# Pass 1 of a cross-attention kernel: ScalarE writes the keys twice, GpSimd subtracts their low parts, and score copies have four places

## The chip, the cores and the metric

One core of one Trainium2 chip runs the whole program. The metric is the time of one execution on the device, in microseconds (us), as the median of several runs. The core has five engines that run side by side and meet at semaphores: TensorE (PE; its weight loads are PEld), VectorE (DVE), ScalarE (ACT), GpSimd (POOL) and SyncE (SP), whose queue starts the transfers.

## What is computed

A block of a Perceiver: cross-attention of 2 x 512 queries over 2 x 8192 context rows, then a self-attention with a tanh gate, then a quantised feed-forward layer. The change touches only the first part:

```
q = layernorm(x) @ Wq.T + bq          # (2, 512, 512), 16 heads of 32
k = ctx @ Wk.T + bk                   # (2, 8192, 512)
v = ctx @ Wv.T + bv                   # (2, 8192, 512)
attn = softmax(q . k * SCALE)         # per head, over the 8192 rows
x = x + (attn . v) @ Wo.T + bo
```

The kernel does this in two passes over the context. Pass 1 projects keys and values, stores them in HBM, and finds for each head and query block the largest score, so that pass 2 can take the exponential with a fixed shift.

## The kernel before

Pass 1 is `project_context`. The context is cut into 32 chunks of 512 rows (16 for each of two batches). Each float32 operand is held as a high part, rounded to the matmul's format, and a low part, the rest; a product is three matmuls (high x high, high x low, low x high).

**A chunk on TensorE.** The scores of chunk c and the projections of chunk c+1 are woven together. A chunk has 16 steps (`CYCLES`, variable y). In each step TensorE makes two score tiles, n = 2y and 2y+1, of 128 x 1024 in PSUM (two matmuls each), and then 4 matmuls (y even) or 5 (y odd) of the next chunk's projections. A projection unit is 9 matmuls, so two steps: a key unit in steps y % 4 = 0, 1, a value unit in steps 2, 3. There is one PSUM tile for keys (`p_ps[0]`) and one for values (`p_ps[1]`), and three places for score tiles (`s_ps`), given out in turn by `SLOTS`:

```
BY_ACT = [n % PAIRS == 0 or n // PAIRS % TPS == TPS - 1 for n in range(NS)]
SLOTS = [n % 3 for n in range(2 * NS - 1)] + [1]
```

So a tile waits until the tile three before it has been emptied; only the last tile of each second chunk takes place 1 again, which tile 29 of that chunk held, two tiles before, and tile 1 of the next chunk takes the same place.

**Who empties a score tile.** `BY_ACT` says it: ScalarE copies each even tile, and the odd one too where y % 4 = 3, as bf16 into `copied` (20 tiles a chunk, in pairs, two places for pairs). VectorE reduces the other 12 straight from PSUM (`reduce_scores`, L480), and folds each copied pair into a running maximum `top` with one bf16 instruction (`merge`, L489, 10 a chunk).

**Who empties a projection.** ScalarE's `evacuate` writes the rounded keys `kh` with their bias (L371) and the values `vs` (L375). It stands after the copies of steps y % 2 = 0: keys in steps y % 4 = 2, values in steps y % 4 = 0. VectorE then reads the same PSUM tile again, subtracts `kh`, and writes the low keys `kl` (`low_keys`, L474, four a chunk, in steps y % 4 = 3). The next key unit may begin on TensorE when `kl_done` says that this is done.

**GpSimd** splits the context of the chunk after next: three pieces for the high part (L120), three for the low part (L125), the low ones each behind a chosen merge (`QUIET`). **SyncE** stores a chunk's `kh` and `kl` once the four low keys are made, then its values, then loads the context four chunks ahead.

After the 16 chunks of a batch VectorE folds `top` (`fold`). All orders are written out by hand, engine by engine; nothing is scheduled by a program. Before pass 1, in `project_queries`, ScalarE evacuates each query tile twice in the same form (L233 whole, L234 rounded).

Of the kernel before, what the change touches and what calls it, by code (L numbers as in the profile page):

```python
# [75 lines left out]
class ContextParts:  # L76
# [40 lines left out]
    def high_piece(self, pool, s, k, one):  # L117
        to, full = self.parts[0][:, s, k, :], self.cx[:, s, k, :]

        piece = pool.tensor_tensor(to, full, one.broadcast_to(full.shape), ALU.mult) if k == 0 else pool.tensor_copy(to, full)  # L120
        piece.then_inc(self.high_split, 1)

    def low_piece(self, pool, c, s, k):
# [114 lines left out]
def project_context(nc, ident, context, bkT, kh_d, kl_d, v_d, shift_h_d, shift_l_d):  # L238
# [7 lines left out]
    with ExitStack() as ctx:  # L246
# [8 lines left out]

        SLOTS = [n % 3 for n in range(2 * NS - 1)] + [1]
        MERGES = NA // 2
        QUIET = (1, 3, 4)
        bk = m.sb("bk", [P, G])
        one = m.sb("one", [P, 1])  # L260
        kh = m.sb("kh", [P, 2, G, CH], F32R)
        kl = m.sb("kl", [P, 2, G, CH], F32R)
        vs = m.sb("vs", [P, 2, G, TPC, P])
        copied = m.sb("copied", [P, 2, 2, 2 * CH], BF16)
        top = m.sb("top", [P, MERGES, 2, 2 * CH], BF16)
        direct = m.sb("direct", [P, 2, ND, 2])
        top_direct = m.sb("top_direct", [P, ND, 2])
# [18 lines left out]
        NPROD = 2 * G * KC * len(PASSES)  # L286
        UNIT = KC * len(PASSES)

        COPY_CREDIT, REDUCE_CREDIT, MERGE_CREDIT, V_CREDIT, KL_CREDIT = 4, 4, 2, 2, 1

        def by_act(n):

# [17 lines left out]
        with nc.Block() as block:  # L310
# [29 lines left out]
            @block.gpsimd  # L340
            def _(pool):
                pool.memset(one[:, :], 1.0).then_inc(one_set, 1)
                pool.wait_ge(one_set, 1)
                with pool.Fori(0, B * NCH // 2 - 1) as i:
                    for s in range(2):

                        pool.wait_ge(v_done, (i * 2 + (s + 1)) * TPC)
                        pool.wait_ge(context.loaded[s], (i + 2) * 16)
                        pool.wait_ge(merged, (i * 2 + s) * MERGES + MERGE_CREDIT)
                        for k in range(KC):  # L350
                            context.high_piece(pool, s, k, one[:, :])
                        for k in range(KC):
                            pool.wait_ge(merged, (i * 2 + s) * MERGES + (QUIET[k] + 1 + MERGE_CREDIT))
                            context.low_piece(pool, i * 2 + (s + 2), s, k)

            @block.scalar
            def _(act):

                act.sem_inc(s_copied, COPY_CREDIT)
                act.sem_inc(v_copied, V_CREDIT)  # L360

                def evacuate(i, s, u):

                    c = i * 2 + s
                    if u == 0:
                        act.wait_ge(k_stored[s], i * 32)
                        act.wait_ge(v_stored[s], i * 16)
                    t = u // 2
                    if u % 2 == 0:
                        act.wait_ge(k_done, c * G + (t + 1))  # L370
                        act.activation(kh[:, s, t, :], p_ps[0][:, :], ACT.Identity,  # L371
                                       bias=bk[:, t:t + 1]).then_inc(k_copied, 1)
                    else:
                        act.wait_ge(v_done, c * TPC + (t + 1))
                        act.activation(vs[:, s, :, t, :], p_ps[1][:, :].rearrange("p (g d) -> p g d", g=G),  # L375
                                       ACT.Copy).then_inc(v_copied, 1)

                def copy_scores(c, s, n):
                    a = by_act(n)
                    act.wait_ge(s_done, c * NS + (n + 1))  # L380
                    if a % 2 == 0:
                        act.wait_ge(merged, c * MERGES + (a // 2 - 1 + MERGE_CREDIT))
                    act.activation(copied[:, a // 2 % 2, a % 2, :], s_ps[SLOTS[s * NS + n]][:, :, :].rearrange("p e k -> p (e k)"),  # L383
                                   ACT.Copy).then_inc(s_copied, 1)

                act.wait_ge(bk_loaded, 16)
                for u in range(2 * G - 1):
                    evacuate(0, 0, u)
                for b in range(B):
                    def chunk(i, s, left, cb):  # L390
                        c = i * 2 + s
                        for y in range(CYCLES):
                            for n in (2 * y, 2 * y + 1):
                                if BY_ACT[n]:
                                    copy_scores(c, s, n)
                            if y == 0:
                                evacuate(i, s, 2 * G - 1)
                            elif y % 2 == 0 and exists(left, 1):
                                evacuate(i + s, 1 - s, y // 2 - 1)

                    every_chunk(act, b, chunk, 2)

            @block.tensor
            def _(pe):
                def products(c, s, n):

                    u, r = divmod(n, UNIT)
                    k, (wp, cp) = r // len(PASSES), PASSES[r % len(PASSES)]
                    if n == 0:
                        pe.wait_ge(low_split, (c + 1) * KC)  # L410
                    t = u // 2
                    first, final = r == 0, r == UNIT - 1
                    if u % 2 == 0:
                        if first:
                            pe.wait_ge(kl_done, c * G + (t + KL_CREDIT))
                        last = pe.matmul(p_ps[0][:, :], wk[wp][:, k, t * P:(t + 1) * P], cxp[cp][:, s, k, :],  # L416
                                         start=first, stop=final)
                        done = k_done
                    else:
                        if first:  # L420
                            pe.wait_ge(v_copied, c * TPC + (t + V_CREDIT))
                        last = pe.matmul(p_ps[1][:, :], cxp[cp][:, s, k, t * P:(t + 1) * P], wv[wp][:, k, :],  # L422
                                         start=first, stop=final)
                        done = v_done
                    if final:
                        last.then_inc(done, 1)
# [37 lines left out]
            def _(dve):  # L464
                dve.sem_inc(s_reduced, REDUCE_CREDIT)
                dve.sem_inc(merged, MERGE_CREDIT)
                dve.sem_inc(kl_done, KL_CREDIT)

                def low_keys(i, s, u):
                    c = i * 2 + s  # L470
                    if u == 0:
                        dve.wait_ge(k_stored[s], i * 32)
                    dve.wait_ge(k_copied, c * G + (u + 1))
                    dve.scalar_tensor_tensor(out=kl[:, s, u, :], in0=p_ps[0][:, :], scalar=bk[:, u:u + 1],  # L474
                                             in1=kh[:, s, u, :].bitcast(F32), op0=ALU.add, op1=ALU.subtract).then_inc(kl_done, 1)

                def reduce_scores(c, s, n):
                    d = n - by_act(n)
                    dve.wait_ge(s_done, c * NS + (n + 1))
                    dve.tensor_reduce(direct[:, s, d, :], s_ps[SLOTS[s * NS + n]][:, :, :], AX.X, ALU.max).then_inc(s_reduced, 1)  # L480

                def merge(c, k, fresh):
                    dve.wait_ge(s_copied, c * NA + (2 * k + 2 + COPY_CREDIT))
                    unit, to = copied[:, k % 2, :, :], top[:, k, :, :]
                    if fresh:
                        dve.tensor_copy(to, unit).then_inc(merged, 1)
                    else:
                        dve.wait_ge(merged, (c - 1) * MERGES + (k + 1 + MERGE_CREDIT))
                        dve.tensor_tensor(to, unit, to, ALU.max).then_inc(merged, 1)  # L489
# [30 lines left out]
                    dve.tensor_copy(mx_rows[:, b * NH * TPS:(b + 1) * NH * TPS].rearrange("p (h e q) -> p h e q", e=2, q=TPS),  # L520
                                    mx[:, b, :, :, :, :].rearrange("p g r q e -> p (g r) e q")).then_inc(mx_turned, 1)

                dve.wait_ge(bk_loaded, 16)
                for u in range(G):
                    low_keys(0, 0, u)
                for b in range(B):
                    def chunk(i, s, left, cb):
                        c = i * 2 + s
                        ready = 0
                        for y in range(CYCLES):  # L530
                            for n in (2 * y, 2 * y + 1):
                                if not BY_ACT[n]:
                                    reduce_scores(c, s, n)
                            while 2 * ready + 2 <= by_act(2 * y):
                                merge(c, ready, cb == 0)
                                ready += 1
                            if y % 4 == 3 and exists(left, 1):
                                low_keys(i + s, 1 - s, y // 4)
                            if y % 8 == 3:

                                merge(c, ready, cb == 0)
                                ready += 1
                        merge_direct(c, s, cb == 0)
                        while ready < MERGES:
                            merge(c, ready, cb == 0)
                            ready += 1

                    every_chunk(dve, b, chunk, 2, 2)
                    fold(b)
                dve.wait_ge(row_done, 1)  # L550
                dve.tensor_scalar(shift[:, :], s_ps[0][:, 0, 0:P], -1.0, None, ALU.mult).then_inc(negated, 1)
# [1182 lines left out]
```

## Time and profile before

| | us |
|---|---|
| median of 3 runs (2634.07 to 2637.72) | 2634.85 |
| the profiled execution | 2638.16 |
| its span, first to last instruction | 2636.4 |
| TensorE busy | 2379.9 (90%) |
| VectorE busy | 2240.7 (85%) |
| ScalarE busy | 2026.6 (77%) |
| GpSimd busy | 302.1 (11%) |
| first to last score matmul of pass 1 | 77.2 to 996.1 |

How to read the rows further down. A row of windows has: window, length, busy us (and instructions) of PE, PEld, DVE, ACT, POOL, the granted TensorE clock as a share of full speed, the DMA share and GB/s. A row of groups has: line, engine, operation, out<-in, shapes, count | busy us, mean ns of one | idle time of the engine just before them, and what ended it. A row of the timeline has: start in us, length in us, engine, line, operation, out<-in, shapes, count, and in brackets the idle time ahead and what ended it. Neighbours of one form are merged into a row, whose length goes from the first start to the last end. Starts are closer than lengths, since instructions of an engine overlap at their ends. Names: `c_sps` score tiles, `c_copied` copies, `c_top` running maximum, `c_direct` results of the reduces, `c_pps` projections, `c_kh` and `c_kl` keys.

### The profile page before, as it was taken

The numbers are of one execution on the slowest core, as the hardware profiler recorded it, in microseconds if no ns is written. First come the engines' busy times: TensorE is split into PE (matmuls) and PEld (weight loads), VectorE is DVE, ScalarE is ACT, GpSimd is POOL, SyncE is SP. The second block draws the span as 40 slices with busy tenths as digits, with TensorE's granted clock in tenths as the row PEclk, the third lists the DMA queues.
The fourth block names the chain that finished last, engine by engine and source line by source line (L and its number), as shares of the span: only waits on it lengthen the run. The fifth ranks groups of instructions, "written<-read, shape, count | busy, mean of one in ns | idle before, by whom it ended". The sixth has DMA issues, their size and how long they took to land. (4 is left out here: it accounts for less than half of the span.)

```text
span 2636.4 us, 37545 instructions
## 1 busy us (share of the span) xinstructions
PE 2379.9 (90%) x12102; PEld 1168.1 (44%) x12105; DVE 2240.7 (85%) x1747; ACT 2026.6 (77%) x2255; POOL 302.1 (11%) x296
## 2 busy tenths in 40 slices
PE   6999999979999985999999999999999985939695
PEld 3655555545555542333333333333333323833272
DVE  3799999999999997999999999999999985170486
ACT  3788888868888884999989898988888861448276
POOL 1122222231221204000000000000000001001000
PEclk9999999989999986999999999999999997969898
DMA  4343343333433425898888887878787751057000
GB/s 183 120 157 129 132 151 136 132 111 129 167 119 131 153 99 127 211 211 192 183 198 193 199 192 192 196 188 181 186 180 183 170 127 48 1 172 167 1 1 32
DMA packets 219653, 381.01 MB, mean 145 GB/s; under 512 B 22688, under 2 KB 121248, under 8 KB 210336
## 3 DMA queue, kind: packets, MB, share of 16 engines
q1 hardware_dynamic: 207024, 304.48, 39.1%
q0 software_dynamic: 9216, 67.11, 13.8%
q10 hardware_dynamic: 3328, 8.39, 0.9%
q8 instruction: 40, 0.66, 0.1%
q14 instruction: 45, 0.37, 0.1%
HBM read 197.32 MB, written 115.47 MB: 119 GB/s over the span
## 5 line engine op out<-in xcount | busy, mean ns | idle before, releaser
L819 ACT ACTIVATE a_pr<-a_sps 128x1024 f32<-128x1024 f32 x1024 | 989.0, 1023 | 147.1 <-PE a_sps L726 101.3
L866 DVE TENSOR_TENSOR a_total<-a_pr,a_total 128x2048 f32<-128x2048 f32 x440 | 1014.1, 2305 | 56.4 <-ACT a_pr L819 5.3
L383 ACT ACTIVATE c_copied<-c_sps 128x1024 bf16<-128x1024 f32 x640 | 634.8, 1024 | 161.7 <-PE c_sps L442 147.9
L726 PE MATMUL a_sps<-a_qs,a_ks 98*128 98x512 f32 x2048 | 615.7, 422 | 35.0 <-ACT a_pr L819 21.2
L726 PEld LDWEIGHTS a_sps<-a_qs,a_ks 98*128 98x128 f32 x2048 | 346.0, 188 | 513.5 <-ACT a_pr L819 449.8
L739 PE MATMUL a_ops<-a_pr,a_v 128*32 128x512 f32 x4096 | 546.3, 605 | 0.9 <-DMA a_v<-values 0.8
L480 DVE TENSOR_REDUCE c_direct<-c_sps 128x2 f32<-128x1024 f32 x384 | 460.2, 1219 | 22.8 <-PE c_sps L442 22.3
L489 DVE TENSOR_TENSOR c_top<-c_copied,c_top 128x2048 bf16<-128x2048 bf16 x300 | 364.8, 1217 | 0.7 <-ACT c_copied L383 0.7
L416 PE MATMUL c_pps<-context_parts,context_wk 128*128 128x512 f32 x1152 | 335.5, 418 | 20.2 <-DVE c_kl L474 14.0
L422 PE MATMUL c_pps<-context_wv,context_parts 128*128 128x512 f32 x1152 | 336.3, 419 | 0.0
L442 PE MATMUL c_sps<-c_kh,context_qh 32*128 32x512 f32 x2048 | 292.4, 503 | 28.3 <-DVE c_direct L480 24.9
L416 PEld LDWEIGHTS c_pps<-context_parts,context_wk 128*128 128x128 f32 x1152 | 198.0, 189 | 114.4 <-issue 51.2
L422 PEld LDWEIGHTS c_pps<-context_wv,context_parts 128*128 128x128 f32 x1152 | 198.6, 189 | 90.7 <-issue 61.1
L442 PEld LDWEIGHTS c_sps<-c_kh,context_qh 32*128 32x128 f32 x2048 | 120.5, 184 | 223.2 <-issue 152.3
L706 POOL DMA_DIRECT2D a_last_total<-a_pr x64 | 52.8, 826 | 1052.0 <-ACT a_pr L819 1035.1
L739 PEld LDWEIGHTS a_ops<-a_pr,a_v 128*32 128x32 f32 x4096 | 80.6, 108 | 190.2 <-issue 185.8
L125 POOL TENSOR_TENSOR context_parts<-context_cx,context_parts 128x512 fp32r<-128x512 f32 x90 | 115.4, 1282 | 326.1 <-DVE c_top L489 298.6
L474 DVE SCALAR_TENSOR_TENSOR c_kl<-c_pps,c_bk,c_kh 128x512 fp32r<-128x512 f32 x128 | 95.4, 745 | 19.8 <-ACT c_kh L371 19.8
L371 ACT ACTIVATE c_kh<-c_pps,c_bk 128x512 fp32r<-128x512 f32 x128 | 87.3, 682 | 13.5 <-PE c_pps L416 13.5
L1405 ACT ACTIVATE r_res<-r_s,r_bias 128x1024 f32<-128x1024 f32 x64 | 68.1, 1111 | 22.0 <-PE r_s L1370 21.9
L375 ACT ACTIVATE c_vs<-c_pps 128x512 f32<-128x512 f32 x128 | 75.9, 593 | 4.7 <-PE c_pps L422 4.7
L120 POOL TENSOR_TENSOR context_parts<-context_cx,c_one 128x512 fp32r<-128x512 f32 x30 | 36.6, 1219 | 358.6 <-DVE c_top L489 316.0
(197 smaller groups left out, 1353.0 us busy)
## 6 DMA issues: line engine op xcount, KB each, us to landing
a_ks<-keys_high SPq DMA_DIRECT2D x512, 128.0 KB, 3.7
a_last_total<-a_pr POOLq DMA_DIRECT2D x64, 1024.0 KB, 8.1
keys_high<-c_kh SPq DMA_DIRECT2D x32, 1024.0 KB, 4.4
keys_low<-c_kl SPq DMA_DIRECT2D x32, 1024.0 KB, 6.7
values<-c_vs SPq DMA_DIRECT2D x32, 1024.0 KB, 8.0
a_ks<-keys_low SPq DMA_DIRECT2D x256, 128.0 KB, 3.8
a_v<-values SPq DMA_DIRECT2D x128, 256.0 KB, 6.1
context_cx<-in_context SPq DMA_DIRECT2D x32, 768.0 KB, 4.2
```

The costliest lines, as they stand in the source:

```text
L125: pool.tensor_tensor(self.parts[1][:, s, k, :], self.cx[:, s, k, :], self.parts[0][:, s, k, :].bitcast(F32), ALU.subtract).then_inc(self.l ...
L383: act.activation(copied[:, a // 2 % 2, a % 2, :], s_ps[SLOTS[s * NS + n]][:, :, :].rearrange("p e k -> p (e k)"), ACT.Copy).then_inc(s_cop ...
L416: last = pe.matmul(p_ps[0][:, :], wk[wp][:, k, t * P:(t + 1) * P], cxp[cp][:, s, k, :], start=first, stop=final)
L422: last = pe.matmul(p_ps[1][:, :], cxp[cp][:, s, k, t * P:(t + 1) * P], wv[wp][:, k, :], start=first, stop=final)
L442: last = pe.matmul(s_ps[SLOTS[s * NS + n]][:, e, :], qh[rows, b * G + g, q * P:(q + 1) * P], kh[rows, s, g, :], start=True, stop=True)
L474: dve.scalar_tensor_tensor(out=kl[:, s, u, :], in0=p_ps[0][:, :], scalar=bk[:, u:u + 1], in1=kh[:, s, u, :].bitcast(F32), op0=ALU.add, op1 ...
L480: dve.tensor_reduce(direct[:, s, d, :], s_ps[SLOTS[s * NS + n]][:, :, :], AX.X, ALU.max).then_inc(s_reduced, 1)
L489: dve.tensor_tensor(to, unit, to, ALU.max).then_inc(merged, 1)
L726: last = pe.matmul(s_ps[SLOTS[u]][:, e, :], ks[:, s, j, t * P:(t + 1) * P], qs[:, r, j, :], start=True, stop=True)
L739: last = pe.matmul(o_ps[rows, :], v[:, s, t, rows], pr[:, place(u), e, :], start=opens, stop=False, skip_group_check=True)
L819: act.activation(pr[:, place(u), :, :], s_ps[SLOTS[u]][:, :, :], ACT.Exp).then_inc(exp_done, 1)
L866: dve.tensor_tensor(to, unit, to, ALU.add).then_inc(summed, 2)
```

## The change

- ScalarE evacuates each key tile twice from PSUM, once as `kh` and then, in the very next instruction, whole in float32 into a new buffer `kf` with four places. Only the second one signals `k_copied`, and it first waits for the place in `kf`.
- VectorE's four `low_keys` a chunk are gone. GpSimd makes `kl` as `kf - kh` in SBUF, four a chunk, each placed behind a chosen merge.
- TensorE's next key unit waits for `k_copied` instead of `kl_done`.
- `copied` has four places for pairs instead of two, and ScalarE waits for merges that much later.
- The last merge of a chunk, with the small merge of the direct results, moves into step 1 of the next chunk (`close`).
- All three high pieces are multiplications by one (before, two were copies), and GpSimd's waits for merges are set anew.

ScalarE, inside pass 1, from a key eviction to the next value eviction. Before:

```order
L371 ACTIVATE c_kh<-c_pps,c_bk 128x512 [waits c_k_done]
L380 REGISTER_ALU
L383 ACTIVATE c_copied<-c_sps 128x1024 [waits c_s_done]
L380 REGISTER_ALU
L382 REGISTER_ALU [waits c_s_done]
L383 ACTIVATE c_copied<-c_sps 128x1024 [waits c_merged]
L380 REGISTER_ALU
L383 ACTIVATE c_copied<-c_sps 128x1024 [waits c_s_done]
L375 ACTIVATE c_vs<-c_pps 128x4x128 [waits c_v_done]
```

and the same stretch of ScalarE in the changed kernel:

```order
L400 ACTIVATE c_kh<-c_pps,c_bk 128x512 [waits c_k_done]
L402 ACTIVATE c_kf<-c_pps,c_bk 128x512 [waits c_kl_done]
L410 REGISTER_ALU
L413 ACTIVATE c_copied<-c_sps 128x1024 [waits c_s_done]
L410 REGISTER_ALU
L412 REGISTER_ALU [waits c_s_done]
L413 ACTIVATE c_copied<-c_sps 128x1024 [waits c_merged]
L410 REGISTER_ALU
L413 ACTIVATE c_copied<-c_sps 128x1024 [waits c_s_done]
L405 ACTIVATE c_vs<-c_pps 128x4x128 [waits c_v_done]
```

The second eviction stands between the first one and the three score copies that follow it.

VectorE, the second half of chunk 1. Before:

```order
L480 TENSOR_REDUCE c_direct<-c_sps 128x2 [waits c_s_done] x2
L489 TENSOR_TENSOR c_top<-c_copied,c_top 128x2048 [waits c_merged,c_s_copied]
L474 SCALAR_TENSOR_TENSOR c_kl<-c_pps,c_bk,c_kh 128x512 [waits c_k_copied]
L489 TENSOR_TENSOR c_top<-c_copied,c_top 128x2048 [waits c_merged,c_s_copied]
L480 TENSOR_REDUCE c_direct<-c_sps 128x2 [waits c_s_done] x2
L489 TENSOR_TENSOR c_top<-c_copied,c_top 128x2048 [waits c_merged,c_s_copied]
```

and in the changed kernel:

```order
L501 TENSOR_REDUCE c_direct<-c_sps 128x2 [waits c_s_done] x2
L510 TENSOR_TENSOR c_top<-c_copied,c_top 128x2048 [waits c_merged,c_s_copied] x2
L501 TENSOR_REDUCE c_direct<-c_sps 128x2 [waits c_s_done] x2
L510 TENSOR_TENSOR c_top<-c_copied,c_top 128x2048 [waits c_merged,c_s_copied]
L501 TENSOR_REDUCE c_direct<-c_sps 128x2 [waits c_s_done]
```

The low keys between the merges are gone; two merges stand next to each other.

The core of the diff (GpSimd, ScalarE, TensorE, VectorE in this order):

```diff
+                def low_keys(c, s, u):
+                    pool.wait_ge(k_copied, c * G + (u + 1))
+                    pool.tensor_tensor(kl[:, s, u, :], kf[:, u, :], kh[:, s, u, :].bitcast(F32), ALU.subtract).then_inc(kl_done, 1)
+                def behind(c, k):
+                    pool.wait_ge(merged, c * MERGES + (k + 1 + MERGE_CREDIT))
...
+                        c = i * 2 + s
+                        behind(c, -2)
+                        low_keys(c, s, G - 1)
+                        pool.wait_ge(v_done, (c + 1) * TPC)
                         pool.wait_ge(context.loaded[s], (i + 2) * 16)
+                        context.high_piece(pool, s, 0, one[:, :])
+                        behind(c, -1)
+                        context.high_piece(pool, s, 1, one[:, :])
+                        behind(c, 1)
+                        context.high_piece(pool, s, 2, one[:, :])
+                        low_keys(c + 1, 1 - s, 0)
+                        behind(c, 2)
+                        context.low_piece(pool, c + 2, s, 0)
+                        behind(c, 3)
+                        context.low_piece(pool, c + 2, s, 1)
+                        behind(c, 4)
+                        low_keys(c + 1, 1 - s, 1)
+                        context.low_piece(pool, c + 2, s, 2)
+                        behind(c, 6)
+                        low_keys(c + 1, 1 - s, 2)
...
                         act.wait_ge(k_done, c * G + (t + 1))
-                        act.activation(kh[:, s, t, :], p_ps[0][:, :], ACT.Identity,
-                                       bias=bk[:, t:t + 1]).then_inc(k_copied, 1)
+                        act.activation(kh[:, s, t, :], p_ps[0][:, :], ACT.Identity, bias=bk[:, t:t + 1])
+                        act.wait_ge(kl_done, c * G + (t + 1 - G + KL_CREDIT))
+                        act.activation(kf[:, t, :], p_ps[0][:, :], ACT.Identity, bias=bk[:, t:t + 1]).then_inc(k_copied, 1)
...
-                        if first:
-                            pe.wait_ge(kl_done, c * G + (t + KL_CREDIT))
+                        if first and not (isinstance(c, int) and c == t == 0):
+                            pe.wait_ge(k_copied, c * G + t)
...
+                            if y == 1 and cb != 0:
+                                close(c - 1, 1 - s, cb == 1)
+
+                            while 2 * ready + 2 <= by_act(2 * y + 2 if y % 8 == 3 else 2 * y):
+                                merge(c, s, ready, cb == 0)
                                 ready += 1
-                            if y % 4 == 3 and exists(left, 1):
-                                low_keys(i + s, 1 - s, y // 4)
```

## Rows read from the trace of the kernel before

**Rows 1.** Windows: busy time of each engine in two stretches of pass 1.

```profile
100.00:500.00 400.00, 390.82 (x1924) 224.86 (x1922) 392.20 (x381) 336.73 (x395) 84.01 (x84) 1.00 0.38 138
563.00:948.00 385.00, 376.24 (x1850) 216.50 (x1847) 376.41 (x367) 324.25 (x381) 78.07 (x79) 1.00 0.38 136
```

**Rows 2.** Groups of instructions between 100 and 500 us.

```profile
L383 ACT ACTIVATE c_copied<-c_sps 128x1024 bf16<-128x1024 f32 x282 | 279.8, 1024 | 63.3 <-PE c_sps L442 58.9
...
L474 DVE SCALAR_TENSOR_TENSOR c_kl<-c_pps,c_bk,c_kh 128x512 fp32r<-128x512 f32 x56 | 41.7, 745 | 0.0
...
L375 ACT ACTIVATE c_vs<-c_pps 128x512 f32<-128x512 f32 x56 | 33.2, 593 | 0.0
```

**Rows 3.** Timeline of ScalarE in chunk 18, and two chunks later.

```profile
620.64 0.68 ACT L371 ACTIVATE c_kh<-c_pps,c_bk 128x512 fp32r<-128x512 f32 x1
621.21 2.94 ACT L383 ACTIVATE c_copied<-c_sps 128x1024 bf16<-128x1024 f32 x3
...
626.53 1.02 ACT L383 ACTIVATE c_copied<-c_sps 128x1024 bf16<-128x1024 f32 x1 [0.74 <-PE c_sps L442]
627.45 0.68 ACT L371 ACTIVATE c_kh<-c_pps,c_bk 128x512 fp32r<-128x512 f32 x1
628.17 2.87 ACT L383 ACTIVATE c_copied<-c_sps 128x1024 bf16<-128x1024 f32 x3
...
677.40 0.68 ACT L371 ACTIVATE c_kh<-c_pps,c_bk 128x512 fp32r<-128x512 f32 x1
```

**Rows 4.** Timeline of TensorE over the same four steps.

```profile
623.02 1.18 PE L416 MATMUL c_pps<-context_parts,context_wk 128*128 128x512 f32 x4
624.14 0.57 PE L442 MATMUL c_sps<-c_kh,context_qh 32*128 32x512 f32 x4
624.64 1.41 PE L416 MATMUL c_pps<-context_parts,context_wk 128*128 128x512 f32 x5
625.98 0.51 PE L442 MATMUL c_sps<-c_kh,context_qh 32*128 32x512 f32 x4
626.42 1.20 PE L422 MATMUL c_pps<-context_wv,context_parts 128*128 128x512 f32 x4
...
630.22 1.21 PE L416 MATMUL c_pps<-context_parts,context_wk 128*128 128x512 f32 x4 [0.31 <-DVE c_kl L474]
```

**Rows 5.** Timeline of ScalarE before pass 1: a query tile evacuated twice.

```profile
27.93 0.69 ACT L233 ACTIVATE q_qf<-q_qps,q_bqs 128x512 f32<-128x512 f32 x1 [2.90 <-PE q_qps L217]
28.52 0.68 ACT L234 ACTIVATE context_qh<-q_qps,q_bqs 128x512 fp32r<-128x512 f32 x1
```

**Rows 6.** Timeline at the end of chunk 19: TensorE, and a reduce of VectorE.

```profile
656.54 0.50 PE L442 MATMUL c_sps<-c_kh,context_qh 32*128 32x512 f32 x2 [0.37 <-DVE c_direct L480]
656.97 0.50 PE L422 MATMUL c_pps<-context_wv,context_parts 128*128 128x512 f32 x1
...
655.27 1.22 DVE L480 TENSOR_REDUCE c_direct<-c_sps 128x2 f32<-128x1024 f32 x1
```

**Rows 7.** Groups of GpSimd over the whole run, shapes kept apart.

```profile
L125 POOL TENSOR_TENSOR context_parts<-context_cx,context_parts 128x512 fp32r<-128x512 f32 x90 | 115.4, 1282 | 326.1 <-DVE c_top L489 298.6 <-DVE c_top L486 27.5
...
L970 POOL TENSOR_TENSOR all_x<-all_x,o_bias 128x512 f32<-128x512 f32 x8 | 22.5, 2846 | 11.8 <-DMA o_bias<-in_bo 11.8
L970 POOL TENSOR_TENSOR all_x<-all_x,p_bias 128x512 f32<-128x512 f32 x8 | 10.0, 1282 | 17.6 <-DMA p_bias<-in_b_o 17.6
```

**Rows 8.** Timeline of GpSimd and VectorE around one low piece of the context.

```profile
638.08 1.28 POOL L125 TENSOR_TENSOR context_parts<-context_cx,context_parts 128x512 fp32r<-128x512 f32 x1 [4.40 <-DVE c_top L489]
...
637.82 2.35 DVE L480 TENSOR_REDUCE c_direct<-c_sps 128x2 f32<-128x1024 f32 x2
640.09 1.22 DVE L489 TENSOR_TENSOR c_top<-c_copied,c_top 128x2048 bf16<-128x2048 bf16 x1
```

**Rows 9.** VectorE's additions at 1033 to 1056 us, then at 1056 to 1100.

```profile
L866 DVE TENSOR_TENSOR a_total<-a_pr,a_total 128x2048 f32<-128x2048 f32 x7 | 21.9, 3129 | 2.4 <-ACT a_pr L819 1.6
...
L866 DVE TENSOR_TENSOR a_total<-a_pr,a_total 128x2048 f32<-128x2048 f32 x19 | 44.4, 2338 | 2.5
```

More of the change, by code:

```diff
@@ L118, in high_piece @@
         to, full = self.parts[0][:, s, k, :], self.cx[:, s, k, :]
-        piece = pool.tensor_tensor(to, full, one.broadcast_to(full.shape), ALU.mult) if k == 0 else pool.tensor_copy(to, full)
+        piece = pool.tensor_tensor(to, full, one.broadcast_to(full.shape), ALU.mult)
         piece.then_inc(self.high_split, 1)
@@ L262, in project_context @@
         kl = m.sb("kl", [P, 2, G, CH], F32R)
+        kf = m.sb("kf", [P, G, CH])
         vs = m.sb("vs", [P, 2, G, TPC, P])
-        copied = m.sb("copied", [P, 2, 2, 2 * CH], BF16)
+        NCOPIED = 4
+        copied = m.sb("copied", [P, NCOPIED, 2, 2 * CH], BF16)
         top = m.sb("top", [P, MERGES, 2, 2 * CH], BF16)
@@ L287, in project_context @@
         UNIT = KC * len(PASSES)
-        COPY_CREDIT, REDUCE_CREDIT, MERGE_CREDIT, V_CREDIT, KL_CREDIT = 4, 4, 2, 2, 1
+        COPY_CREDIT, REDUCE_CREDIT, MERGE_CREDIT, V_CREDIT, KL_CREDIT = 4, 4, NCOPIED, 2, G
         def by_act(n):
@@ L343, in _ @@
                 pool.wait_ge(one_set, 1)
+                pool.sem_inc(kl_done, KL_CREDIT)
+                def low_keys(c, s, u):
[3 more added lines that the diff above has]
+                    pool.wait_ge(merged, c * MERGES + (k + 1 + MERGE_CREDIT))
+                for u in range(G - 1):
+                    low_keys(0, 0, u)
                 with pool.Fori(0, B * NCH // 2 - 1) as i:
                     for s in range(2):
-                        pool.wait_ge(v_done, (i * 2 + (s + 1)) * TPC)
+                        c = i * 2 + s
+                        behind(c, -2)
+                        low_keys(c, s, G - 1)
+                        pool.wait_ge(v_done, (c + 1) * TPC)
                         pool.wait_ge(context.loaded[s], (i + 2) * 16)
[L349 to L354, printed above, removed]
+                        context.high_piece(pool, s, 0, one[:, :])
[13 more added lines that the diff above has]
+                        low_keys(c + 1, 1 - s, 2)
+                c = B * NCH - 2
+                low_keys(c, 0, G - 1)
+                for u in range(G):
+                    low_keys(c + 1, 1, u)
             @block.scalar
@@ L381, in copy_scores @@
                     if a % 2 == 0:
-                        act.wait_ge(merged, c * MERGES + (a // 2 - 1 + MERGE_CREDIT))
-                    act.activation(copied[:, a // 2 % 2, a % 2, :], s_ps[SLOTS[s * NS + n]][:, :, :].rearrange("p e k -> p (e k)"),
+                        act.wait_ge(merged, c * MERGES + (a // 2 + 1 - NCOPIED + MERGE_CREDIT))
+                    act.activation(copied[:, (s * MERGES + a // 2) % NCOPIED, a % 2, :], s_ps[SLOTS[s * NS + n]][:, :, :].rearrange("p e k -> p (e k)"),
                                    ACT.Copy).then_inc(s_copied, 1)
@@ L466, in _ @@
                 dve.sem_inc(merged, MERGE_CREDIT)
[L467 to L475, printed above, removed]
                 def reduce_scores(c, s, n):
@@ L480, in reduce_scores, with merge @@
                     dve.tensor_reduce(direct[:, s, d, :], s_ps[SLOTS[s * NS + n]][:, :, :], AX.X, ALU.max).then_inc(s_reduced, 1)
-                def merge(c, k, fresh):
+                def merge(c, s, k, fresh):
                     dve.wait_ge(s_copied, c * NA + (2 * k + 2 + COPY_CREDIT))
-                    unit, to = copied[:, k % 2, :, :], top[:, k, :, :]
+                    unit, to = copied[:, (s * MERGES + k) % NCOPIED, :, :], top[:, k, :, :]
                     if fresh:
@@ L521, in fold, with close @@
                                     mx[:, b, :, :, :, :].rearrange("p g r q e -> p (g r) e q")).then_inc(mx_turned, 1)
-                dve.wait_ge(bk_loaded, 16)
-                for u in range(G):
-                    low_keys(0, 0, u)
                 for b in range(B):
+                    def close(c, s, fresh):
+                        merge(c, s, MERGES - 1, fresh)
+                        merge_direct(c, s, fresh)
                     def chunk(i, s, left, cb):
@@ L533, in chunk @@
                                     reduce_scores(c, s, n)
-                            while 2 * ready + 2 <= by_act(2 * y):
-                                merge(c, ready, cb == 0)
+                            if y == 1 and cb != 0:
+                                close(c - 1, 1 - s, cb == 1)
+                            while 2 * ready + 2 <= by_act(2 * y + 2 if y % 8 == 3 else 2 * y):
+                                merge(c, s, ready, cb == 0)
                                 ready += 1
-                            if y % 4 == 3 and exists(left, 1):
-                                low_keys(i + s, 1 - s, y // 4)
[L539 to L546, printed above, removed]
+                        assert ready == MERGES - 1
                     every_chunk(dve, b, chunk, 2, 2)
+                    close((b + 1) * NCH - 1, 1, False)
                     fold(b)
```

1 line of the change is left out of this document (removed).

## The prediction

> **What bounds the kernel now.** I read first how busy the engines are in two undisturbed stretches of pass 1, the only stage that the change touches: in 400 us VectorE works 392, TensorE 391, ScalarE 337 and GpSimd 84, at a granted clock of 1.00 [rows 1]. So VectorE and TensorE are both nearly full, and ScalarE looks as if it had a sixth of its time to spare. Then the groups of pass 1: VectorE's low keys cost 41.7 of these 400 us, and ScalarE's score copies had 63.3 us of idle time ahead of them, 58.9 of it waiting for score matmuls [rows 2]. Last the order in time. The same key eviction comes at 620.64 and, two chunks on, at 677.40 [rows 3]: a chunk takes 56.76 / 2 = **28.38 us**. VectorE's share of that is 392.2/400 x 28.38 = 27.8 us, which is why it sets the pace today. Its grip shows on TensorE twice: a key projection starts 0.31 us late because the low keys have not yet left its one PSUM place (at 630.22 [rows 4]), and in an odd chunk the last score tile waits 0.37 us for a reduce [rows 6].
>
> I call one of the sixteen turns of a chunk a step, and of four steps in a row A, B, C, D (y % 4 = 0, 1, 2, 3). TensorE does two score tiles a step, then 4 projection matmuls (A, C) or 5 (B, D). The tiles take turns in three PSUM places, so a tile starts when the tile three before it has been emptied. ScalarE's order is: C one copy, **key eviction**; D two copies; A one copy, value eviction; B one copy.
>
> **The change, part by part.**
>
> *VectorE loses the low keys*: four a chunk, 41.7 us per 400, so 41.7/400 x 28.38 = 3.0 us a chunk [rows 2]. That leaves 27.8 - 3.0 = 24.9 us. TensorE no longer waits for them; it waits for the second key eviction instead, which would end at 627.45 + 0.59 + 0.69 = 628.73 where it now waits until 630.22 [rows 3 to 5].
>
> *ScalarE gains a second eviction per key*, 4 a chunk. The nearest rows are the two evictions of one PSUM tile in the query stage, of the same form: 0.69 us long, the second starting 27.93 -> 28.52 = 0.59 us after the first [rows 5]. Bounds: 0.69 if nothing overlapped; 0.48 if it ran like a value eviction (mean 593 ns [rows 2], less the 0.11 us by which neighbours on ScalarE overlap: 0.68 long, next start after 0.57 [rows 3]). I take 0.59, the same operation. ScalarE's own sum grows from 336.7/400 x 28.38 = 23.9 to 26.3 us a chunk, still under 28.38. A sum alone would call it hidden.
>
> *But it lies on a loop between ScalarE and TensorE.* From the copy of one step C to that of the next:
> copy of C to high keys, 0.92 (626.53 -> 627.45 [rows 3]);
> high keys to whole keys, the new link, 0.59 [rows 5];
> whole keys to first copy of D, 0.57 (as 620.64 -> 621.21 [rows 3]);
> two starts further, to the copy of A: a run of three copies takes 2.87 and one 1.02, so 0.925 each, 1.85 [rows 3];
> that copy runs 1.02 and hands its place to TensorE after 0.05 (reduce ends 655.27 + 1.22 = 656.49, matmul starts 656.54 [rows 6]), 1.07;
> the odd tile of B, to the first projection, 0.43 (656.54 -> 656.97 [rows 6]);
> five projections to the tiles of C, 1.34 (624.64 -> 625.98 [rows 4]);
> tile of C to its copy, 0.55 (625.98 -> 626.53 [rows 4, 3]).
> The sum is 7.32 us for four steps, **29.28 us a chunk**. Without the new link it is 6.73, or 26.9 a chunk, which lies under the present 28.38: today the loop has slack, and the change uses more than all of it. ScalarE's idle time is no cover, since it falls at the step where ScalarE waits for tiles that TensorE could not start because of ScalarE.
>
> To this comes a place at every second boundary of chunks. The last tile of an odd chunk takes place 1, and tile 1 of the next chunk needs it back. There the loop goes over the second copy of D instead of the copy of A: 0.92 + 0.59 + 0.57 + 0.925 + 1.07 + 0.43, then four projections 1.12 (623.02 -> 624.14), the tiles of B 0.44 (625.98 -> 626.42), five projections 1.34 [rows 4], and 0.55: 7.96, which is 0.64 more than 7.32. Half of that per chunk is 0.32. The new period is 29.28 + 0.32 = **29.60 us**, 1.22 more than now.
>
> TensorE alone needs 8 x (0.43 + 1.12 + 0.44 + 1.34) = 26.6 us a chunk, so it follows the loop.
>
> *GpSimd gains four subtractions a chunk.* They have the form of its low parts, 1.28 us [rows 7], so it works some 12 us of 29.6. It doesn't set the pace by itself. What it may cost is VectorE time. Today's pieces lie beside reduces: the one at 638.08 ends at 639.36, and two reduces fill 637.82 to 640.09 [rows 8]. The new order gives two of the double windows (after merges 1 and 4) two pieces, of 2.3 to 2.6 us, and two single ones one piece of 1.28, beside reduces that start 1.13 apart; about six ends hang over a merge by 0.2 to 0.5 us, 2 us a chunk in all. 24.9 + 2 = 26.9 stays under 29.6: hidden by the wait of VectorE for scores.
> The row that bears on a full collision: eight GpSimd additions that ran beside VectorE additions took 2.85 us each, against 1.28 for the same shape elsewhere, and VectorE's took 3.13 instead of 2.34 [rows 7, 9]. The Trainium skill (SBUF — State Buffer, Who interferes with whom) says that a VectorE instruction with two SBUF inputs and a GpSimd instruction that reads SBUF exclude each other, and that whichever comes second waits for the other's end. The trace agrees that both sides pay, 0.79 us on VectorE and 1.57 us on GpSimd. By the rule's limit, a whole piece of 1.28 us for each of ten merges, VectorE's chunk would be 24.9 + 12.8 = 37.7 us; by the row it is the 32.8 us of rival 3 below.
>
> *Four places for copied pairs, and a chunk's last merge put into the next chunk*: they let merges lag. With the loop on the way to the end and VectorE with some 3 us to spare, they are worth nothing. *High parts by multiply for all three pieces*: GpSimd only, inside the 12 us. *The key store* on SyncE waits for the fourth low part, now made after merge 8 on GpSimd; value store and context load are queued behind it, some 2 us later than now, with a chunk of 29 us until their places are needed. Nothing.
>
> *Outside*: the first projections, the fold after chunk 15 and chunk 31 (without projections, so without key evictions) keep their length. So the loop counts for the 31 chunks 0 to 30: 31 x 1.22 = **+38 us**. The profiled execution took 2638.16 us with a span of 2636.4; against the median of 2634.85 the forecast is **2673 us**. With the bounds of the eviction (0.48 and 0.69) the period shifts by -0.44 and +0.40, so 2659 to 2685.
>
> **The rivals.**
>
> 1. *Faster*: the eviction falls into ScalarE's idle time after all, and TensorE's sum with the boundary rules, 26.6 + 0.3 = 26.9 us a chunk. 31 x -1.5 = -46, 2589 us. It decides where the added link is short: at (28.38 - 0.32 - 26.92)/4 = 0.28 us the loop equals today's period, and below it the kernel gains. For it: VectorE really is the fullest engine. Against: nothing follows an eviction of this size in less than 0.57 us [rows 3, 5]. 11 in 100.
> 2. *No change*: link and relief cancel at about 0.28 us, 2635 us. 5 in 100.
> 3. *Slower by far*: GpSimd's pieces and the merges collide in full. Ten pieces at 0.79 us make VectorE 24.9 + 7.9 = 32.8 us a chunk, more than the loop: 31 x 4.4 = +137, 2772 us. It decides from six full collisions a chunk (24.9 + 6 x 0.79 = 29.6). Against: pieces start behind merges and mostly face reduces. 8 in 100.
>
> **How the numbers follow.** 76 in 100 for the loop, 2673. The range 2640 to 2700 takes in its bounds, a link that is partly hidden below, and partial collisions above (each 0.5 us a chunk adds 15 us); it leaves out rival 1 and most of rival 3. About 0.2%, 5 us, is what a measurement can tell from no change. Slower 0.76 + 0.08 = 0.84, same 0.05, faster 0.11.
>
> **What would show it.** In the changed profile the same key eviction should come back after 59.2 us for two chunks. Whole keys should start 0.59 us after high keys; TensorE's longest waits in pass 1 should be score tiles waiting for ScalarE's copies, together 7.32 - 26.6/4 = 0.67 us in four steps; VectorE busy near 85 to 91% and TensorE near 93%, clock still 1.00. The forecast is wrong if the odd tile of B doesn't wait for the copy of A, or if whole keys start without holding back the copies of D; rival 3 if merges grow well past 1.22 us.

## The result, and the profile after

| | before | changed |
|---|---|---|
| median, us | 2636.28 | 2678.02 |
| lowest to highest, us | 2634.07 to 2642.45 | 2676.85 to 2678.73 |
| span of the profiled execution, us | 2636.4 | 2676.9 |

The ratio is 1.0155 with a 95% interval from 1.0143 to 1.0167: the change costs 42 us. The forecast was 2673 us, with a range of 2640 to 2700.

The first view again is the windows, of two undisturbed stretches of pass 1 in the changed kernel (columns as in [rows 1]).

```profile
100.00:500.00 400.00, 398.12 (x1836) 230.35 (x1834) 349.15 (x311) 342.89 (x433) 160.27 (x134) 1.00 0.37 134
590.00:975.00 385.00, 382.84 (x1770) 222.11 (x1768) 336.24 (x300) 330.21 (x416) 154.81 (x131) 1.00 0.35 129
```

VectorE is relieved: 349 of 400 us where it was 392. GpSimd nearly doubles. ScalarE grows by only 6 us in 400, although each chunk gives it four evictions more, because a stretch of 400 us now holds fewer chunks. TensorE seems busier than before, 398 instead of 391, and yet it does less: 1836 matmuls instead of 1924 [rows 1]. So the busy time of TensorE hides waits here, and the count of its instructions shows them.

All of the loss lies in pass 1. The answer for the line of the score matmuls, which gives their first and last start in us, reads in the changed kernel

```profile
L472 PE MATMUL c_sps<-c_kh,context_qh x2048: 489/497/792, 77.3 to 1036.2; 32*128 32x512 f32 x187
```

against 77.2 to 996.1 before: 958.9 - 918.9 = 40.0 us, of 40.5 us by which the spans differ.

The timeline of ScalarE over two groups of four steps, and the same key eviction two chunks on, answers to [rows 3]:

```profile
629.71 1.02 ACT L413 ACTIVATE c_copied<-c_sps 128x1024 bf16<-128x1024 f32 x1 [0.83 <-PE c_sps L472]
630.63 0.68 ACT L400 ACTIVATE c_kh<-c_pps,c_bk 128x512 fp32r<-128x512 f32 x1
631.20 0.69 ACT L402 ACTIVATE c_kf<-c_pps,c_bk 128x512 f32<-128x512 f32 x1
631.77 2.86 ACT L413 ACTIVATE c_copied<-c_sps 128x1024 bf16<-128x1024 f32 x3
634.48 0.64 ACT L405 ACTIVATE c_vs<-c_pps 128x512 f32<-128x512 f32 x1
635.03 1.02 ACT L413 ACTIVATE c_copied<-c_sps 128x1024 bf16<-128x1024 f32 x1
637.01 1.02 ACT L413 ACTIVATE c_copied<-c_sps 128x1024 bf16<-128x1024 f32 x1 [0.96 <-PE c_sps L472]
...
639.07 2.86 ACT L413 ACTIVATE c_copied<-c_sps 128x1024 bf16<-128x1024 f32 x3
...
644.37 1.02 ACT L413 ACTIVATE c_copied<-c_sps 128x1024 bf16<-128x1024 f32 x1 [1.04 <-PE c_sps L472]
...
680.99 1.02 ACT L413 ACTIVATE c_copied<-c_sps 128x1024 bf16<-128x1024 f32 x1 [0.96 <-PE c_sps L472]
...
689.01 1.02 ACT L413 ACTIVATE c_copied<-c_sps 128x1024 bf16<-128x1024 f32 x1 [0.84 <-PE c_sps L472]
689.93 0.68 ACT L400 ACTIVATE c_kh<-c_pps,c_bk 128x512 fp32r<-128x512 f32 x1
```

The copy of a step C comes back after 637.01 - 629.71 = 7.30 us, then after 7.36; the loop was put at 7.32. At the boundary behind an odd chunk it takes 689.01 - 680.99 = 8.02 us, where 7.96 was forecast. The whole eviction starts 0.57 us after the high one and the first copy of D 0.57 us after that. Two chunks take 689.93 - 630.63 = 59.30 us, so one takes 29.65 where 29.60 was forecast and 28.38 stood before. Note the idle time in front of the copy of C, 0.83 to 1.04 us: it is no shorter than in the kernel before (0.74 to 0.98; [rows 3] has one of 0.74), on an engine that now holds up the others.

What it holds up stands in the timeline of TensorE (as [rows 4]):

```profile
638.02 0.56 PE L472 MATMUL c_sps<-c_kh,context_qh 32*128 32x512 f32 x4
638.51 1.43 PE L452 MATMUL c_pps<-context_wv,context_parts 128*128 128x512 f32 x5
639.87 0.79 PE L472 MATMUL c_sps<-c_kh,context_qh 32*128 32x512 f32 x4
640.59 1.19 PE L446 MATMUL c_pps<-context_parts,context_wk 128*128 128x512 f32 x4
641.71 0.76 PE L472 MATMUL c_sps<-c_kh,context_qh 32*128 32x512 f32 x4
642.40 1.41 PE L446 MATMUL c_pps<-context_parts,context_wk 128*128 128x512 f32 x5
643.75 0.51 PE L472 MATMUL c_sps<-c_kh,context_qh 32*128 32x512 f32 x4
```

Four score matmuls that start together make a row of 0.51 us (643.75, as 625.98 in [rows 4]). After the key eviction the rows of steps A and B last 0.79 and 0.76: the odd tile starts some 0.27 us after the even one, since its place has not been emptied. In step B it waits for the copy of A: the three copies that start at 639.07 end at 641.93, and the odd tile starts 0.25 us after 641.71, at 641.96. No idle time is printed, because the first pair's modelled end reaches over the gap.

### The profile page after: what moved, and what is told of

Same layout as the page of the kernel before. It is cut to its first block and busy times, and to the rows that moved or that the text cites. A ratio compares the mean times of both kernels' runs of the same rounds, so it can differ in the third digit from the quotient of the medians.

```text
span 2676.9 us, 37782 instructions
## 1 busy us (share of the span) xinstructions
PE 2436.5 (91%) x12102; PEld 1203.6 (45%) x12105; DVE 2182.8 (82%) x1619; ACT 2077.1 (78%) x2383; POOL 490.4 (18%) x424
## 5 line engine op out<-in xcount | busy, mean ns | idle before, releaser
L510 DVE TENSOR_TENSOR c_top<-c_copied,c_top 128x2048 bf16<-128x2048 bf16 x300 | 380.5, 1269 | 34.3 <-ACT c_copied L413 33.8
L472 PE MATMUL c_sps<-c_kh,context_qh 32*128 32x512 f32 x2048 | 352.0, 503 | 27.3 <-DVE c_direct L501 24.7
L472 PEld LDWEIGHTS c_sps<-c_kh,context_qh 32*128 32x128 f32 x2048 | 156.0, 184 | 246.6 <-issue 146.2
L350 POOL TENSOR_TENSOR c_kl<-c_kf,c_kh 128x512 fp32r<-128x512 f32 x128 | 165.7, 1295 | 316.7 <-DVE c_top L510 256.2
L120 POOL TENSOR_TENSOR context_parts<-context_cx,c_one 128x512 fp32r<-128x512 f32 x90 | 99.8, 1109 | 184.2 <-DVE c_top L510 159.0
L402 ACT ACTIVATE c_kf<-c_pps,c_bk 128x512 f32<-128x512 f32 x128 | 88.4, 691 | 0.0
```

The lines of the kernel that those rows point to most:

```text
L350: pool.tensor_tensor(kl[:, s, u, :], kf[:, u, :], kh[:, s, u, :].bitcast(F32), ALU.subtract).then_inc(kl_done, 1)
L472: last = pe.matmul(s_ps[SLOTS[s * NS + n]][:, e, :], qh[rows, b * G + g, q * P:(q + 1) * P], kh[rows, s, g, :], start=True, stop=True)
```

## The experiments

Each kernel was timed against the kernel before; ratios are to it, with 95% intervals.

| kernel | median, us | ratio |
|---|---|---|
| changed kernel | 2678.02 | 1.0155 (1.0143 to 1.0167) |
| before, with the second eviction | 2678.67 | 1.0164 (1.0149 to 1.0180) |
| changed, without the whole eviction | 2625.24 | 0.9947 (0.9926 to 0.9968) |
| changed, with a third eviction | 2751.15 | 1.0442 (1.0426 to 1.0458) |
| changed, without GpSimd's subtractions | 2678.20 | 1.0148 (1.0127 to 1.0169) |
| before, with four places and the moved merge | 2662.80 | 1.0092 (1.0071 to 1.0114) |
| before, with four places alone | 2635.26 | 1.0001 (0.9991 to 1.0010) |
| rounding moved off the loop | 2626.21 | 0.9965 (0.9953 to 0.9977) |

### The second eviction alone, in the kernel before

```diff
-                        act.activation(kh[:, s, t, :], p_ps[0][:, :], ACT.Identity,
-                                       bias=bk[:, t:t + 1]).then_inc(k_copied, 1)
+                        act.activation(kh[:, s, t, :], p_ps[0][:, :], ACT.Identity, bias=bk[:, t:t + 1])
+                        act.activation(kf[:, t, :], p_ps[0][:, :], ACT.Identity, bias=bk[:, t:t + 1]).then_inc(k_copied, 1)
```

> The kernel before with the second, whole eviction of each key tile added on ScalarE behind the first, into a buffer that nobody reads; VectorE's low keys come after it, GpSimd does its old work. Theory (the loop between ScalarE and TensorE): the added link alone makes the chunk some 29.6 us, so 2670 to 2685 us, although VectorE still makes the low keys. Rival (what slows the changed kernel is GpSimd's new pieces or the moved merge): neither is here, so 2636 to 2645 us.

Measured 2678.67 us, the time of the changed kernel, with nothing of it but this instruction. The windows of this kernel:

```profile
100.00:500.00 400.00, 398.09 (x1836) 230.44 (x1834) 378.98 (x365) 342.91 (x432) 80.13 (x81) 1.00 0.37 134
```

TensorE makes the same 1836 matmuls in 400 us as in the changed kernel, while VectorE still carries the low keys (379 us, against 349) and GpSimd does its old work (80 us, against 160). VectorE's low keys start later here too, since they wait for the second eviction; but no wait of TensorE's matmuls for them is listed any more, where the kernel before had 6.6 us in 400 (its row stands further down). So the eviction suffices for the whole loss, and VectorE's relief, once this loop sets the pace, is worth nothing.

### The changed kernel without the whole eviction

```diff
-                        act.activation(kh[:, s, t, :], p_ps[0][:, :], ACT.Identity, bias=bk[:, t:t + 1])
-                        act.wait_ge(kl_done, c * G + (t + 1 - G + KL_CREDIT))
-                        act.activation(kf[:, t, :], p_ps[0][:, :], ACT.Identity, bias=bk[:, t:t + 1]).then_inc(k_copied, 1)
+                        act.activation(kh[:, s, t, :], p_ps[0][:, :], ACT.Identity, bias=bk[:, t:t + 1]).then_inc(k_copied, 1)
...
+                pool.memset(kf[:, :, :], 0.0).then_inc(one_set, 1)
```

> The changed kernel without the whole eviction: GpSimd subtracts from a buffer that is set to zero once, so the low keys are wrong; all else stays. Theory: the loop falls from 7.32 to 6.73 us for four steps, below the present pace, and what is left is the relief of VectorE. TensorE's own sum and the waits at chunk ends give 27.0 to 28.1 us a chunk, so 2590 to 2630 us, in any case below the kernel before. Rival (collisions of GpSimd and VectorE): all pieces are still there, so it stays at 2670 to 2680 us.

Measured 2625.24 us: 52.8 less than the changed kernel, 12.4 less than the kernel before in the same comparison (2637.64). All of GpSimd's pieces, the four places and the moved merge are in it, so they are not what costs. The other half of the reading is how small the relief of VectorE is: its low keys are gone, 3.0 us a chunk on the fullest engine, and that gives 12.4 / 31 = 0.4 us a chunk. It is about what TensorE's matmuls had waited for the low keys, 6.6 us in 400 or 0.5 us a chunk; no such wait is listed here. The windows:

```profile
100.00:500.00 400.00, 398.34 (x1959) 230.91 (x1955) 373.92 (x332) 342.51 (x403) 171.18 (x143) 1.00 0.39 142
```

TensorE makes 1959 matmuls in 400 us, where it made 1924 [rows 1]; its own sum of 26.6 us a chunk would allow 1924 x 28.38 / 26.6 = 2053. VectorE (374 us) isn't full either. Short waits between score tiles are left: by the starts of the matmuls in this trace, TensorE waits 9.3 us of 400 for ScalarE's copies and 5.1 for VectorE's reduces, 1.0 us a chunk together.

### A third eviction

```diff
-        kf = m.sb("kf", [P, G, CH])
+        kf = m.sb("kf", [P, 2, CH])
+        kx = m.sb("kx", [P, CH])
...
-                        act.activation(kf[:, t, :], p_ps[0][:, :], ACT.Identity, bias=bk[:, t:t + 1]).then_inc(k_copied, 1)
+                        act.activation(kf[:, t % 2, :], p_ps[0][:, :], ACT.Identity, bias=bk[:, t:t + 1])
+                        act.activation(kx[:, :], p_ps[0][:, :], ACT.Identity, bias=bk[:, t:t + 1]).then_inc(k_copied, 1)
```

> The changed kernel with a third eviction of each key tile behind the second, into a scratch buffer (and two places instead of four for the whole keys, to make room). Theory: the loop grows by one more link of 0.57 us, four times a chunk, 31 x 2.28 = 71 us, so 2749 us (2738 to 2760). Rival (ScalarE still has idle time to hide it): 2680 to 2700 us.

Measured 2751.15 us, 73.1 more than the changed kernel where 71 were expected. The timeline of ScalarE in this kernel:

```profile
623.30 1.02 ACT L415 ACTIVATE c_copied<-c_sps 128x1024 bf16<-128x1024 f32 x1 [1.05 <-PE c_sps L474]
624.22 0.68 ACT L401 ACTIVATE c_kh<-c_pps,c_bk 128x512 fp32r<-128x512 f32 x1
624.79 0.69 ACT L403 ACTIVATE c_kf<-c_pps,c_bk 128x512 f32<-128x512 f32 x1
625.36 0.70 ACT L404 ACTIVATE c_kx<-c_pps,c_bk 128x512 f32<-128x512 f32 x1
625.92 2.87 ACT L415 ACTIVATE c_copied<-c_sps 128x1024 bf16<-128x1024 f32 x3
...
631.19 1.02 ACT L415 ACTIVATE c_copied<-c_sps 128x1024 bf16<-128x1024 f32 x1 [0.97 <-PE c_sps L474]
```

From copy of C to copy of C is 7.89 us, 0.59 and 0.53 more than the changed kernel's 7.30 and 7.36: a link of 0.57 us (624.79 to 625.36) passes through in full. ScalarE stands idle for 1.05 and 0.97 us in front of these copies as before; idle time of that kind hides nothing.

### The changed kernel without GpSimd's subtractions

```diff
-                    pool.tensor_tensor(kl[:, s, u, :], kf[:, u, :], kh[:, s, u, :].bitcast(F32), ALU.subtract).then_inc(kl_done, 1)
+                    pool.sem_inc(kl_done, 1)
```

> The changed kernel without GpSimd's four subtractions a chunk (the low keys are set to zero once and stored as such); ScalarE still evacuates each key twice. Theory: 2678 us as with them, within 5 us, since VectorE waits for scores anyway. Rival (collisions): the time falls to 2636 to 2650 us.

Measured 2678.20 us, the same as with them. The merges meet fewer pieces; the groups of the changed kernel and of this one, 100 to 500 us, in two fences:

```profile
L510 DVE TENSOR_TENSOR c_top<-c_copied,c_top 128x2048 bf16<-128x2048 bf16 x132 | 166.1, 1258 | 14.9 <-ACT c_copied L413 14.8
```

```profile
L511 DVE TENSOR_TENSOR c_top<-c_copied,c_top 128x2048 bf16<-128x2048 bf16 x132 | 164.3, 1244 | 16.4 <-ACT c_copied L414 16.3
```

Both have idle time in front, waiting for ScalarE's copies: a merge that loses 0.01 us on average delays nothing. That rules out collisions with the subtractions; GpSimd's other pieces are ruled out by the kernel without the whole eviction, which has them all.

### The places and the moved merge

The kernel before with `NCOPIED = 4` and the last merge of a chunk moved into step 1 of the next, and then with the places alone:

```diff
-        copied = m.sb("copied", [P, 2, 2, 2 * CH], BF16)
+        NCOPIED = 4
+        copied = m.sb("copied", [P, NCOPIED, 2, 2 * CH], BF16)
...
+                            if y == 1 and cb != 0:
+                                close(c - 1, 1 - s, cb == 1)
...
-                        merge_direct(c, s, cb == 0)
-                        while ready < MERGES:
-                            merge(c, ready, cb == 0)
-                            ready += 1
```

> The kernel before with only the four places for copied pairs and the last merge of a chunk moved into step 1 of the next. Theory: neither lies on the way to the end, 2636 us within 5 us. Rival (the moved merge delays VectorE's reduces at the start of a chunk, which hold TensorE): about 1 us a chunk, 2660 to 2670 us.

Measured 2662.80 us: my theory missed by 27, its rival was nearer. The groups of TensorE at the key projections, 100 to 500 us, first of the kernel before, then of this one:

```profile
L416 PE MATMUL c_pps<-context_parts,context_wk 128*128 128x512 f32 x509 | 148.1, 417 | 6.6 <-DVE c_kl L474 6.6
```

```profile
L417 PE MATMUL c_pps<-context_parts,context_wk 128*128 128x512 f32 x490 | 143.1, 418 | 18.7 <-DVE c_kl L475 18.7
L417 PEld LDWEIGHTS c_pps<-context_parts,context_wk 128*128 128x128 f32 x489 | 83.3, 188 | 60.0 <-DVE c_kl L475 30.9 <-issue 16.8
```

TensorE's wait for the low keys grows from 6.6 to 18.7 us. The rival had named the reduces; what waited were the key projections. That left open which of the two edits does it:

> The kernel before with four places for copied pairs and nothing else; the last merge stays at the end of its chunk. The first theory had both parts of that pair of edits worth nothing and missed (2663 us). Now: the moved merge is the cause, since it pushes VectorE's next low keys back and TensorE waits for those, so the places alone give 2636 us within 5 us. Rival (the places themselves cost, by more of the copies running ahead): 2650 to 2663 us.

Measured 2635.26 us against 2635.34: the places alone are worth nothing, so the moved merge is the cause: the ratios differ by 0.0091, some 24 us. A merge moved later stands in the way of the low keys behind it. The move does a second thing: GpSimd's high pieces wait for a chunk's last merge, so they move along with it, and in every chunk two of them now run beside a later merge. VectorE, then GpSimd, in the kernel with the moved merge:

```profile
314.40 1.61 DVE L490 TENSOR_TENSOR c_top<-c_copied,c_top 128x2048 bf16<-128x2048 bf16 x1
...
314.31 2.16 POOL L120 CAST context_parts<-context_cx 128x512 fp32r<-128x512 f32 x2
```

The merge takes 1.61 us instead of 1.22, the two pieces 2.16 instead of 1.17, and the next low keys stand right behind that merge. So up to 0.4 of the 0.8 us a chunk may be this collision; no run parts the two. In the changed kernel VectorE makes no low keys, so this price can't arise there; what the moved merge does in the changed kernel was not tried by itself.

### Rounding moved off the loop

The loop names the repair: one pass over the keys may stay on it, the other has to go elsewhere. Here ScalarE evacuates each key tile once, whole, and rounds it from SBUF three steps later, behind the copy of a step B. TensorE's tiles wait for rounded keys group by group, and GpSimd's pieces are placed anew behind merges.

```diff
-                        act.activation(kh[:, s, t, :], p_ps[0][:, :], ACT.Identity, bias=bk[:, t:t + 1])
                         act.wait_ge(kl_done, c * G + (t + 1 - G + KL_CREDIT))
                         act.activation(kf[:, t, :], p_ps[0][:, :], ACT.Identity, bias=bk[:, t:t + 1]).then_inc(k_copied, 1)
...
+                def round_key(i, s, t):
+                    c = i * 2 + s
+                    if t == 0:
+                        act.wait_ge(k_stored[s], i * 32)
+                    act.wait_ge(k_copied, c * G + (t + 1))
+                    act.activation(kh[:, s, t, :], kf[:, t, :], ACT.Copy).then_inc(kh_done, 1)
...
+                            if y == 1:
+                                round_key(i, s, G - 1)
+                            elif y % 4 == 1 and exists(left, 1):
+                                round_key(i + s, 1 - s, y // 4 - 1)
...
-                    if n == 0:
-                        pe.wait_ge(k_copied, (c + 1) * G)
+                    if n % (NS // G) == 0:
+                        pe.wait_ge(kh_done, c * G + (g + 1))
```

> The changed kernel with the two ScalarE passes over the keys parted: it evacuates each key tile once, whole, and rounds it three steps later from SBUF, behind the copy of a step B, where it was idle; TensorE's score tiles wait for rounded keys per group, and GpSimd's pieces stand in another order. Theory: only one eviction is left on the loop, so the pace is that of the kernel without the whole eviction (2625 us), 2617 to 2632 us, below both kernels. Rival (the sum of ScalarE's work is what counts, not its place): 2678 us. Rival (GpSimd's pieces, now later, hold up merges): 2640 to 2670 us.

Measured 2626.21 us, ratio 0.9965 (0.9953 to 0.9977): below both kernels, by 9 us against the one and 52 against the other. The timeline of ScalarE, and then the windows:

```profile
626.84 1.02 ACT L419 ACTIVATE c_copied<-c_sps 128x1024 bf16<-128x1024 f32 x1 [0.45 <-PE c_sps L484]
627.76 0.68 ACT L401 ACTIVATE c_kf<-c_pps,c_bk 128x512 f32<-128x512 f32 x1
628.33 2.94 ACT L419 ACTIVATE c_copied<-c_sps 128x1024 bf16<-128x1024 f32 x3
631.17 0.59 ACT L404 ACTIVATE c_vs<-c_pps 128x512 f32<-128x512 f32 x1
631.90 1.02 ACT L419 ACTIVATE c_copied<-c_sps 128x1024 bf16<-128x1024 f32 x1
632.82 0.62 ACT L412 ACTIVATE c_kh<-c_kf 128x512 fp32r<-128x512 f32 x1
633.64 1.02 ACT L419 ACTIVATE c_copied<-c_sps 128x1024 bf16<-128x1024 f32 x1 [0.20 <-PE c_sps L484]
```

```profile
100.00:500.00 400.00, 398.39 (x1955) 231.00 (x1953) 378.22 (x331) 371.83 (x460) 172.30 (x144) 1.00 0.38 138
```

From copy of C to copy of C is 633.64 - 626.84 = 6.80 us (6.97 in the four steps before). ScalarE does as many instructions a chunk as in the changed kernel, and is busier (372 of 400 us against 343), in a kernel that is 52 us faster: the rounding now fills the idle time that stood in front of the copy of C, 0.83 to 1.04 us there and 0.20 to 0.45 here. GpSimd's pieces do hold up merges, as the second rival had it: merges average 1.315 us here, against 1.217 in the kernel before. They don't set the pace: TensorE makes 1955 matmuls in 400 us, nearly the 1959 of the kernel without the whole eviction.

## Why the prediction was right, and where it missed

**The loop.** Forecast 7.32 us for four steps, measured 7.30 and 7.36; forecast 29.60 us a chunk, measured 29.65; forecast +38 us, measured +42. The eviction alone gives the whole loss, taking it away takes the loss away, and one more makes the loop longer by what it takes. That the loop closes through the copy of A and the odd tile of B is read from the timeline. The starts of the matmuls in the traces, 100 to 500 us, give the sum of TensorE's waits between score tiles that end with a copy of ScalarE's: 7.1 us in the kernel before, 33.6 in the changed one, 33.7 with the eviction alone, 9.3 without it, 60.0 with a third. The third eviction shows that a link is paid four times a chunk (73.1 / 31 / 4 = 0.59 us each).

**The whole eviction.** Taken as 0.59 us from the query stage [rows 5]; it measured 0.57 (630.63 to 631.20). The bounds 0.48 and 0.69 held it.

**VectorE's relief worth nothing under the loop.** Confirmed: with the low keys on VectorE and the added eviction the time is the same. But that VectorE "sets the pace today" was too strong a reading of 392 busy us in 400: without its low keys the kernel gains 0.4 us a chunk, about what TensorE had waited for them.

**Collisions.** This step was over-sized. Forecast were six ends hanging over, 2 us a chunk; merges grew from 1.217 us ([rows 8] shows one of 1.22) to 1.258 on average, ten a chunk, 0.4 us; 26 of 132, two a chunk, took over 1.3 us. VectorE's sum came to 25.9 us a chunk, where 26.9 was forecast. The 24.9 without collisions was itself some 0.3 too low: it takes off the low keys at their full length of 0.745 us, while the next instruction starts 0.66 us after them. The clearest one in the changed kernel, VectorE and then GpSimd:

```profile
638.66 1.49 DVE L510 TENSOR_TENSOR c_top<-c_copied,c_top 128x2048 bf16<-128x2048 bf16 x1
...
637.79 1.28 POOL L125 TENSOR_TENSOR context_parts<-context_cx,context_parts 128x512 fp32r<-128x512 f32 x1 [1.26 <-DVE c_top L510]
```

The piece ends at 639.07, so it covers the merge's first 0.41 us, and the merge takes 0.27 us longer. The Trainium skill (SBUF — State Buffer, Who interferes with whom) has the second instruction wait for the first one's end; the direction agrees with the trace, in which the merge pays and the piece keeps its 1.28 us, and its size is below a wait of the full 0.41. It fits that VectorE itself waits for scores, 35.0 us of 400 in front of the reduces, which leaves the pieces more room than the spacing of 1.13 us that I had used; this was not tried by itself.

**The last merge of a chunk.** "Worth nothing" agrees with the time of the changed kernel, but I carried it over to the kernel before, where the moved merge cost some 24 us. The step that failed there is that a merge may lag freely: it may only while nothing behind it on VectorE is waited for by TensorE, and it takes along the GpSimd pieces that wait for it.

**What should have shown it.** The key eviction did come back after 59.3 us (forecast 59.2), and VectorE was busy 87% (85 to 91). Two signs were wrong. TensorE was not busy 93% but 99.5%, and its waits for copies are hardly listed as idle time. The waits are there: the 33.6 us above are 0.62 us in four steps, where 0.67 was forecast. But they come as two of 0.27 us and smaller ones, each shorter than the modelled end of the matmuls before it. The number of matmuls per 400 us would have been the sign to name: 1924 x 28.38 / 29.60 = 1845, measured 1836.

**The rivals.** "Faster" put the turning point at a link of 0.28 us. Without the link the kernel does gain, 12 us and not the 46 of that rival: the price there took TensorE's sum for the pace, 26.9 us a chunk, while 28.38 - 0.4 = 28.0 was left. More than half of the difference is the short waits for copies that remain without the link, 9.3 us in 400 or 0.6 a chunk, which the sum leaves out.

## What to carry to other kernels

Before an instruction is moved to the engine with the most idle time, follow the loop that its result closes: here ScalarE had 16% to spare and not one spare moment between a key tile and the third score copy after it. Sum the links of that loop from start to start and compare with the present period; what a loop can't take, the same engine may still take a few steps later, as the rounding from SBUF showed. And a busy share near 100% on a pipelined engine says little: count its instructions per stretch.

## What had not been expected

- TensorE's busy time rose from 391 to 398 us in 400 while it completed 88 matmuls fewer (1836 against 1924): waits of some 0.27 us between score tiles vanish in the modelled ends.
- A merge whose first 0.41 us a GpSimd piece covered lost 0.27 us, not 0.41, and the full collisions of [rows 7, 9] did not come up in pass 1 of the changed kernel.
- Putting one 1.2 us merge a few instructions later, with the same work, cost the kernel before some 24 us, 0.8 us in each chunk, and brought GpSimd pieces beside a merge that had not met one.
